# Plain 64-float rows gathered in two message layers of a graph network

**Profile.** One profiled execution on the slowest core, in us unless ns is written; L12 is line 12 of the kernel. 1 busy time (PEld: TensorE's weight loads), 2 busy tenths in 40 slices (PEclk: granted clock), 3 DMA queues, 4 the chain that ended last, 5 costly groups with the idle time before them and its releaser, 6 DMA issues. The chain is left out here.

```text
span 12989.0 us, 175442 instructions
## 1 busy us (share of the span) xinstructions
PE 7185.5 (55%) x37878; PEld 5951.1 (46%) x37878; DVE 6166.4 (47%) x18466; ACT 2417.2 (19%) x6598; POOL 9336.7 (72%) x8449
## 2 busy tenths in 40 slices
PE   3444444666666666266666642212123748888886
PEld 3444444555555555266666632111112425555553
DVE  4444444555555555255555542222225835555553
ACT  1000000111111111011111110000002514444442
POOL 3888887777777777777777746777774057777775
PEclk9999999555555555566565665555556959999998
DMA  6666665222222222333333322333335926666663
GB/s 137 114 112 112 114 112 84 21 21 22 21 21 21 21 21 22 79 101 101 100 101 100 103 87 74 92 92 92 92 92 153 304 72 178 176 174 179 174 181 104
DMA packets 1545589, 1290.86 MB, mean 99 GB/s; under 512 B 922431, under 2 KB 1123536, under 8 KB 1543250
## 3 DMA queue, kind: packets, MB, share of 16 engines
q1 hardware_dynamic: 947362, 710.18, 19.7%
q0 software_dynamic: 450496, 296.99, 16.4%
q10 hardware_dynamic: 147680, 283.11, 5.8%
HBM read 762.72 MB, written 526.65 MB: 99 GB/s over the span
## 5 line engine op out<-in xcount | busy, mean ns | idle before, releaser
L583 POOL DMA_INDIRECT agg_part<-ag_sums,ag_row x1076 | 1717.1, 1596 | 506.3 <-issue 324.4
L2288 POOL DMA_INDIRECT l_q<-node_wide,l_idx x1616 | 1693.0, 1048 | 503.6 <-issue 455.6
L1353 POOL DMA_INDIRECT l_q<-normed_rows,l_idx x1616 | 1610.1, 996 | 503.4 <-issue 492.2
L875 POOL DMA_INDIRECT records<-pl_rec,pl_place x1612 | 1579.1, 980 | 506.0 <-issue 411.8
L1867 POOL DMA_INDIRECT l_q<-node_rows,l_idx x1616 | 1524.8, 944 | 499.1 <-issue 492.1
L1888 PE MATMUL l_qt<-ident,l_q 128*128 128x128 f32 x808 | 225.3, 434 | 1622.2 <-DMA l_q<-node_rows,l_idx 1622.2
L752 PE MATMUL pl_picks<-pl_table,pl_pick 104*128 104x64 f32 x3224 | 1027.0, 438 | 0.0
L887 POOL DMA_INDIRECT agg_part<-pl_sums,pl_row x536 | 840.8, 1569 | 163.3 <-issue 123.1
L1934 DVE TENSOR_TENSOR_SCAN l_a<-l_marks,l_a,l_vt 128x512 f32<-128x512 bf16 x202 | 258.6, 1280 | 1446.3 <-PE l_qt L1888 1446.3
L1888 PEld LDWEIGHTS l_qt<-ident,l_q 128*128 128x128 f32 x808 | 144.6, 217 | 1702.9 <-DMA l_q<-node_rows,l_idx 1702.9
L752 PEld LDWEIGHTS pl_picks<-pl_table,pl_pick 104*128 104x128 f32 x3224 | 877.2, 332 | 0.0
(11 more groups left out here) (349 smaller groups left out, 18669.9 us busy)
## 6 DMA issues: line engine op xcount, KB each, us to landing
src_wide<-zeros SPq DMA_DIRECT2D x404, 256.0 KB
l_vr<-src_rows SPq DMA_DIRECT2D x404, 256.0 KB, 3.2
l_vr<-src_wide SPq DMA_DIRECT2D x404, 256.0 KB
seg_wide<-l_ob ACTq DMA_DIRECT2D x404, 256.0 KB, 2.1
src_rows<-zeros SPq DMA_DIRECT2D x404, 128.0 KB
l_marks<-same_as_before SPq DMA_DIRECT2D x404, 128.0 KB, 3.1
seg_rows<-l_ob ACTq DMA_DIRECT2D x202, 256.0 KB, 2.1
u_dram<-l_u ACTq DMA_DIRECT2D x202, 256.0 KB, 2.9
```

The costliest lines, as they stand in the source:

```text
L583: nc.gpsimd.indirect_dma_start(c.agg_parts[n], bass.IndirectOffsetOnAxis(row[g.s][:, k:k + 1], 0), sums[g.s][:, k, :], None, compute_op=AL ...
L875: nc.gpsimd.indirect_dma_start(c.records, bass.IndirectOffsetOnAxis(place[r.s][:, k:k + 1], 0), rec[r.s][:, k, :], None).then_inc(S[f"rec_ ...
L1353: nc.gpsimd.indirect_dma_start(q[g.s][:, k, h * (D + 1):(h + 1) * (D + 1)], None, c.normed_rows[h], bass.IndirectOffsetOnAxis(idx[g.s // 2 ...
L2288: nc.gpsimd.indirect_dma_start(q[g.s][:, k, :], None, c.node_wide, bass.IndirectOffsetOnAxis(idx[g.s // 2][:, g.s2 * T + k:g.s2 * T + k + ...
```

**Old kernel.**

| what | value |
|---|---|
| median of 3 runs | 13002.08 us (12993.3 to 13030.25) |
| profiled execution's own time; its span | 12990.7 us; 12989.0 us |
| POOL busy in the span | 9336.7 us (72%) |
| PE busy in the span | 7185.5 us (55%) |
| DVE busy; ACT busy | 6166.4 us (47%); 2417.2 us (19%) |
| L1353, layer 0's gathers: POOL busy, idle before them | 1610.1 us, 503.4 us |
| L2288, layer 3's gathers: POOL busy, idle before them | 1693.0 us, 503.6 us |
| L2288 gathers, first to last start; min, median, max | 10632.6 to 12817.2 us; 940, 944, 1939 ns |
| L2324, layer 3's accumulating matmuls, PE busy | 494.7 us, 3232 instructions |
| POOL's one wait for the first projected rows of layer 3 (L1072) | 90.0 us |

**Reference program.**

```python
# layer 0
Wh = h @ W + b
Wr, Wc = Wh[row], Wh[col]
dot = sum(Wr * Wc, -1); nr = sqrt(sum(Wr * Wr, -1)); nc = sqrt(sum(Wc * Wc, -1))
sim = dot / maximum(nr * nc, EPS)
prop_pos = segment_sum((base * relu(sim))[:, None] * Wc, row)      # prop_neg likewise
...
# layer 3, x: [6250, 64], ew1: [64 + 64 + 16 + 1, 128]
edge_input = concatenate([x[row], x[col], edge_attr, edge_weight / 5], -1)
m_ij = silu(silu(edge_input @ ew1 + eb1) @ ew2 + eb2)
agg = segment_sum(m_ij, row)
```

**Patch.** Layer 0 gathers plain rows of 64 floats from one table that both halves of the group share; the two tables with norms and the block that made them are gone. The norm of the destination side is now computed for each edge: ScalarE squares the turned rows and four more matmuls a group sum them. Layer 3 gathers 64 unprojected floats into a tile in which the record of attributes stands beside them; the 81 columns are turned together, and one pair of stacked weights (64 + 17 rows) replaces the attributes' matmul and the four accumulating ones. The projection ahead of layer 3 makes only the source half. In both loops GpSimd waits for an earlier event before it fills a buffer again.

```diff
@@ -1076,7 +1076,7 @@
         @block.sync
         def _(sp):
             sp.wait_ge(kept, NB)
-            sp.dma_start(table.rearrange("(p j) d -> p j d", p=P), out[:, :, spot_width:width]).then_inc(put, 16)
+            sp.dma_start(c.node_rows.rearrange("(p j) d -> p j d", p=P), rows).then_inc(put, 16)
             if split:
                 sp.wait_ge(mids, 2)
                 sp.wait_ge(c.spot_sem, c.spotted)
@@ -1309,12 +1309,12 @@
             return [sb(f"{name}{s}", shape, dt) for s in range(n)]
 
         idx = many(2, "idx", [P, 2, 2 * T], I32)
-        q = many(4, "q", [P, T, 2 * (D + 1)])
+        q = many(4, "q", [P, T, 2 * D])
         vr = many(4, "vr", [P, T, 2 * D])
         marks = many(4, "marks", [P, UE])
-        rt = many(2, "rt", [P, T * 2])
+        rt = many(2, "rt", [P, 2 * T * 2])
         wide, ob = many(2, "wide", [P, T, 2, D]), many(2, "ob", [P, UE])
-        a, a2, b, prod, seg = (many(2, n, [P, UE]) for n in ("a", "a2", "b", "prod", "seg"))
+        a, a2, b, b2, prod, seg = (many(2, n, [P, UE]) for n in ("a", "a2", "b", "b2", "prod", "seg"))
         den, rcp, sim, pos, mix = (sb(n, [P, T * 2]) for n in ("den", "rcp", "sim", "pos", "mix"))
         msg = sb("msg", [P, UE])
         halves = sb("halves", [P, 2])
@@ -1346,12 +1346,12 @@
             def body(g):
                 pool.wait_ge(S["staged"], g.q2 + 1)
                 if g.late(4):
-                    pool.wait_ge(S["weights_made"], g.n - 3)
+                    pool.wait_ge(S["t_up"], g.n - 3)
                 waited(pool, S["pool_waited"])
                 for h in range(2):
                     for k in range(T):
                         nc.gpsimd.indirect_dma_start(
-                            q[g.s][:, k, h * (D + 1):(h + 1) * (D + 1)], None, c.normed_rows[h],
+                            q[g.s][:, k, h * D:(h + 1) * D], None, c.node_rows,
                             bass.IndirectOffsetOnAxis(idx[g.s // 2][:, h, g.s2 * T + k:g.s2 * T + k + 1], 0))\
                             .then_inc(S[f"gathered{g.s}"], 16)
 
@@ -1369,7 +1369,7 @@
                 if g.late(2):
                     pe.wait_ge(S["prodded"], g.n - 1)
                 for k in range(T):
-                    t.transpose(by_tile(qt[g.s2][:, :])[:, k, :], q[g.s][:, k, 1:1 + 2 * D], c.ident[:, :])
+                    t.transpose(by_tile(qt[g.s2][:, :])[:, k, :], q[g.s][:, k, :], c.ident[:, :])
                 for k in range(T):
                     mm = t.transpose(by_tile(vt[g.s2][:, :])[:, k, :], vr[g.s][:, k, :], c.ident[:, :])
                 mm.then_inc(S["t_up"], 1)
@@ -1378,7 +1378,7 @@
 
                 pe.wait_ge(S["squared"], g.n + 1)
                 pe.wait_ge(S["prodded"], g.n + 1)
-                for n, rows in enumerate((a2, prod)):
+                for n, rows in enumerate((b2, a2, prod)):
                     for k in range(T):
                         at = (n * T + k) * 2
                         mm = t.matmul(sums_ps[g.s2][:, at:at + 2], by_tile(rows[g.s2][:, :])[:, k, :], halves[:, :],
@@ -1435,16 +1435,17 @@
                 if g.late(2):
                     act.wait_ge(S["weighted"], g.n - 1)
                 a_.copy(b[g.s2][:, :], qt[g.s2][:, :]).then_inc(S["b_kept"], 1)
-                act.wait_ge(S["filled"], g.n + 1)
                 if g.late(2):
                     act.wait_ge(S["sums_up"], g.n - 1)
+                a_.activation(b2[g.s2][:, :], qt[g.s2][:, :], ACT.Square).then_inc(S["b_kept"], 1)
+                act.wait_ge(S["filled"], g.n + 1)
                 a_.activation(a2[g.s2][:, :], a[g.s2][:, :], ACT.Square).then_inc(S["squared"], 1)
 
             def roots(g):
                 act.wait_ge(S["sums_up"], g.n + 1)
                 if g.late(2):
                     act.wait_ge(S["weights_made"], g.n - 1)
-                a_.activation(rt[g.s2][:, :], sums_ps[g.s2][:, 0:T * 2], ACT.Sqrt).then_inc(S["rooted"], 1)
+                a_.activation(rt[g.s2][:, :], sums_ps[g.s2][:, 0:T * 4], ACT.Sqrt).then_inc(S["rooted"], 1)
 
             def give(g):
                 act.wait_ge(S["out_up"], g.n + 1)
@@ -1509,7 +1510,7 @@
 
             def multiply(g):
                 dve.wait_ge(S["filled"], g.n + 1)
-                dve.wait_ge(S["b_kept"], g.n + 1)
+                dve.wait_ge(S["b_kept"], 2 * g.n + 2)
                 if g.late(2):
                     dve.wait_ge(S["sums_up"], g.n - 1)
                 v.tensor_tensor(prod[g.s2][:, :], a[g.s2][:, :], qt[g.s2][:, :], ALU.mult).then_inc(S["prodded"], 1)
@@ -1521,12 +1522,10 @@
                     dve.wait_ge(S["weights_made"], g.n)
                 if g.late(2):
                     dve.wait_ge(S["weights_up"], g.n - 1)
-                st.run(v.tensor_tensor(den[:, :].rearrange("p (k h) -> p k h", h=2),
-                                       rt[g.s2][:, :].rearrange("p (k h) -> p k h", h=2),
-                                       q[g.s][:, :, 0:2 * (D + 1):2 * D + 1], ALU.mult))
+                st.run(v.tensor_tensor(den[:, :], rt[g.s2][:, 0:T * 2], rt[g.s2][:, T * 2:T * 4], ALU.mult))
                 st.run(v.tensor_scalar(den[:, :], den[:, :], COS_EPS, None, ALU.max))
                 st.run(v.reciprocal(rcp[:, :], den[:, :]))
-                st.run(v.tensor_tensor(sim[:, :], rcp[:, :], sums_ps[g.s2][:, T * 2:T * 4], ALU.mult))
+                st.run(v.tensor_tensor(sim[:, :], rcp[:, :], sums_ps[g.s2][:, T * 4:T * 6], ALU.mult))
 
                 st.run(v.tensor_scalar(pos[:, :], sim[:, :], 0.0, mixes[:, 3:4], ALU.max, ALU.mult))
                 st.run(v.scalar_tensor_tensor(mix[:, :], sim[:, :], mixes[:, 1:2], pos[:, :], ALU.mult, ALU.add))
@@ -1564,36 +1563,15 @@
             gather_up(quad(HU - 1))
 
 
-def normed_tables(c, wh):
+def keep_rows(c, wh):
 
     nc = c.nc
-    made, rooted, out = (c.sem(n) for n in ("norms_made", "norms_rooted", "normed_out"))
-    with ExitStack() as local:
-        full = local.enter_context(nc.sbuf_tensor("normed", [P, NJ, D + 2], F32))
-        sq = local.enter_context(nc.sbuf_tensor("squares", [P, NJ, D], F32))
-        total = local.enter_context(nc.sbuf_tensor("square_sum", [P, NJ], F32))
-        block = local.enter_context(nc.Block())
-
-        @block.vector
-        def _(dve):
-            st = Steps(dve, made)
-            st.run(nc.vector.tensor_tensor(sq[:, :, :], wh[:, :, :], wh[:, :, :], ALU.mult))
-            st.run(nc.vector.tensor_reduce(total[:, :], sq[:, :, :], AX_X, ALU.add))
-
-        @block.scalar
-        def _(act):
-            nc.scalar.copy(full[:, :, 1:1 + D], wh[:, :, :])
-            act.wait_ge(made, 2)
-            nc.scalar.activation(full[:, :, 0], total[:, :], ACT.Sqrt)
-            nc.scalar.activation(full[:, :, D + 1], total[:, :], ACT.Sqrt).then_inc(rooted, 1)
-
+    out = c.sem("rows_out")
+    with nc.Block() as block:
         @block.sync
         def _(sp):
-            sp.wait_ge(rooted, 1)
-            for h in range(2):
-                sp.dma_start(c.normed_rows[h].rearrange("(p j) d -> p j d", p=P), full[:, :, h:h + D + 1])\
-                    .then_inc(out, 16)
-            sp.wait_ge(out, 32)
+            sp.dma_start(c.node_rows.rearrange("(p j) d -> p j d", p=P), wh[:, :, :]).then_inc(out, 16)
+            sp.wait_ge(out, 16)
 
 
 def layer0_tiles(c, n, stack):
...
-        normed_tables(c, wh)
+        keep_rows(c, wh)
...
@@ -2155,7 +2133,7 @@
-        project_and_place(c, h, wp[:, :], bp[:, :], pq, 2 * D, D, c.node_rows, c.src_rows)
+        project_and_place(c, h, wp[:, :], bp[:, :], pq, 2 * D, D, pq[:, :, D:2 * D], c.src_rows)
@@ -2222,11 +2200,11 @@
                 st.run(v.tensor_tensor(c.xs[:, :, :], c.xs[:, :, :], agg[:, :, :], ALU.add))
 
 
-def layer3_edges(c, w_attr, w2, b2):
+def layer3_edges(c, w_rows, w2, b2):
 
 
     nc = c.nc
-    DF = DE + 1
+    DF = D + DE + 1
     names = ("pool_waited", "sync_waited", "staged", "t_up", "feat_up", "feat_kept", "pre_up", "filled", "summed", "hid_made",
              "msg_up", "msg_made", "seg_made", "out_up", "out_copied", "begun",
              "rows_in0", "rows_in1", "rows_in2", "rows_in3",
@@ -2242,8 +2220,7 @@
             return [sb(f"{name}{s}", shape, dt) for s in range(n)]
 
         idx = many(2, "idx", [P, 2 * T], I32)
-        q, vr = (many(4, n, [P, T, HID]) for n in ("q", "vr"))
-        rec = many(4, "rec", [P, T, RW])
+        q, vr = many(4, "q", [P, T, D + RW]), many(4, "vr", [P, T, HID])
         marks = many(4, "marks", [P, UE], BF16)
         feat = many(2, "feat", [DF, UE])
         a, total, hid, msg, seg, ob = (many(2, n, [P, UE]) for n in
@@ -2263,9 +2240,10 @@
         def _(sp):
             def body(g):
                 if g.late(4):
+                    sp.wait_ge(S["feat_up"], g.n - 3)
                     sp.wait_ge(S["t_up"], g.n - 3)
                 waited(sp, S["sync_waited"])
-                sp.dma_start(rec[g.s][:, :, :], unit_rows(c.records, g)).then_inc(S[f"feat_in{g.s}"], 16)
```

(38 more changed lines are left out.)

**After the run.** About level: a run takes 0.32% less time than it did.

| | before | after |
|---|---|---|
| median of 20 runs each | 13022.89 us (12965.01 to 13043.58) | 12964.84 us (12944.34 to 13020.04) |
| profiled span | 12989.0 us | 12963.9 us |
| first scatter of the first stage (L583) | 181.2 us | 135.6 us |
| layer 0's gathers, first to last start | 5467.5 to 7568.9 us | 5432.6 to 7533.2 us |
| layer 3's gathers, first to last start | 10632.6 to 12817.2 us | 10596.6 to 12788.6 us |

The ratio is 0.9968, with a 95% interval of 0.9957 to 0.9978: some 42 us won. (The mean times of the 20 runs lie 42.6 us apart, the medians in the table 58.1 us.) Both loops that were to become shorter kept their length: layer 0's gathers run from first to last start in 2101.4 us before and 2100.6 after, layer 3's in 2184.6 and 2192.0.

The account below looks back on a forecast made before the run. GpSimd's indirect gathers were taken to bound both edge loops, with a floor of 2024 us each. Savings of 45 + 90 us plus two terms of some 15 us summed to 165 us, giving 12,845 us, range 12,730 to 13,000.

Parts of the forecast that it names:

- the price of a gather: Layers 0 and 3 edge loops: 996 and 1048 ns gathers would near the 944 ns of plain 64-float rows.
- 45 + 90 us: Layers 0 and 3 edge loops: estimated savings, half of the 90 and 173 us from reaching the floor.
- GpSimd sets the pace: Both edge loops: 1616 indirect gathers per loop, busy time plus the idle before them, fill the loop.
- the floor of 944 ns: Gather time in the loop already fetching plain 64-float rows; gives a loop floor of 2024 us.
- the distance to the floor: Layers 0 and 3: loops of 2114 and 2197 us against 2024; reaching it would give 90 and 173 us.
- The norm block: Norm table block: it goes, with one of its two stores, saving some 15 us.
- The narrower projection of layer 3: Layer 3's projection: becomes half as wide, saving some 15 us.
- TensorE's added sums in layer 0: Layer 0: four more column sums a group, about 2.00 us; some 6.6 us of a 10.6 us group, still fitting.
- The way to slower: Layer 3: TensorE's clock falls from 0.95 to 0.60, loop grows some 250 us, time about 13,180 us; slower 0.12.
- Cutting the reads of records into pieces: Layer 3: each 320-byte read becomes four of 80 bytes, a reason to expect only half the gather saving.

**Why the prediction was wrong.**

**What the time came from.** The change won 42 us (ratio 0.9968, 0.9957 to 0.9978), and the win lies ahead of both loops. The block that made two tables of rows with norms is gone; its two stores held SyncE's next load from 109.65 to 152.27 us, the plain store that replaces them holds it from 101.19 to 107.04 us, and the first scatter starts 45.6 us sooner. With that block alone put back the changed kernel took 13001.05 us, 1.0019 of the kernel before run beside it (1.0 to 1.0037), and the first scatter started at 187.5 us, for 181.2 in the kernel before and 135.6 after the change.

**The step that failed: the price of a gather.** The forecast was 12,845 us (its terms, taken from 13,002 us, give 12,837), with 45 + 90 us from gathers whose narrower rows would bring their 996 and 1048 ns nearer to the 944 ns of the loop that already fetched 64 floats. The loops gave 0.8 us (2101.4 to 2100.6) and -7.4 us (2184.6 to 2192.0); the means after are 996 and 1052 ns. That the median, 12,964.84 us, still lies between the forecast's bounds of 12,730 and 13,000 is luck: a term put at 15 us gave three times as much. The reading that GpSimd sets the pace held, and so did the floor of 944 ns, but the distance to the floor was put down to row width and DMA traffic. It is VectorE: a gather that starts while VectorE runs a long instruction with both tensor inputs in SBUF waits for its end. In the kernel before, 299 of the 300 gathers over 970 ns among the 1616 of layer 3 had started inside the scan of marks and messages, and none in the nearly as long scan with an input in PSUM. With only the message tile moved to PSUM, layer 3's gathers fell to 944 ns on average and the changed kernel to 12788.76 us (0.9844 of the kernel before); the kernel before, with 512-byte rows, fell with the same move to the same 944 ns and to 12819.56 us (0.9881). So halving the rows bought this loop nothing, with the wait or without it. In layer 0 (317 of its 318 gathers over 970 ns had started in such an instruction) the cause is read from the timeline alone; no run moved an input of its two SBUF-only instructions.

The Trainium skill's page "SBUF — State Buffer", section "SBUF: two separate sides", states this rule: VectorE and GpSimd share a pair of ports as an exclusive lock, which a VectorE instruction with two SBUF inputs holds for its whole length against a GpSimd instruction that reads SBUF. The traces agree in this: the gather reads its list of rows (`l_idx`) from SBUF, a blocked one ended about 0.76 us after the scan, for 0.94 us alone, and with one input in PSUM the wait vanished. The same rule gives the pair to whichever of the two starts first and holds back the other; that side did not show here: the 305 scans of messages that started while a gather ran, in layer 3 of the kernel before, took their usual 1283 to 1286 ns.

**What should have warned.** The kernel before had the sign in sight: layer 3's gathers had a minimum of 940, a median of 944 and a maximum of 1939 ns. A wider row would lengthen all of them; a mean lifted by a minority asks who is running when those start.

**The smaller terms.** The norm block was put at 15 us and measured 45.6: its two stores were priced without the time that SyncE's queue waits for them, though the trace of the kernel before had VectorE idle for 45.99 us ahead of the layout of the edges, until the load behind these stores landed. The narrower projection of layer 3 was put at 15 us; from the last start of the fetch before it (10465.3 us, then 10436.7) to the first gather the time went from 167.3 to 159.9 us, so 7.4.

**What held.** TensorE's added sums in layer 0 (1559 us busy in 2005, for 1237) still fitted under the gathers. The way to slower, a lower TensorE clock in layer 3, came in part, 0.84 for 0.95 as the mean grant of that stretch, and did not lengthen the loop: TensorE was busy for 1429 of 2000 us, and GpSimd waited for it only 4.9 us in that loop. Cutting the reads of records into pieces left the DMA share at 0.62 for 0.64.

**What to carry to other kernels.**

Read the minimum, median and maximum of a line before its mean: if the median sits at the floor, look in the timeline at what runs when the slow ones start. Where GpSimd's indirect DMAs set the pace, try to keep one tensor input of VectorE's long instructions in PSUM; with the message tile of layer 3 in PSUM its loop went from 2192.0 to 2017.5 us and the ratio to the kernel before from 0.9968 to 0.9844, some 160 us more, nearly four times what the change won. And a table's store costs what the queue behind it waits, which can be more than its bytes suggest: here two stores with about twice the bytes held it for 42.6 us, one for 5.9.

**What the runs showed of the hardware.**

The time of an indirect gather of 128 rows on GpSimd did not depend on the row's width: 944 ns on average for 256 and for 512 bytes, where nothing held it, at DMA shares from 0.33 (the untouched loop of layer 2) to 0.68 (layer 3 with 512-byte rows), with about 310 ns between one and the next. A scan of 1.28 us with both inputs in SBUF lengthened a gather that started in it to as much as 1940 ns; with one input in PSUM the scan took the same 1.28 us and the longest gather 972 ns. A gather that was already running when the scan began was not lengthened (305 such in layer 3 before, at most 961 ns).
